# Attention with the scores and the maxima in two row halves of TensorE

### What does this kernel compute?

```python
b, s, d = x.shape          # 2, 2048, 256
h, hd = (H, d // H)        # 16, 16
scale = 1.0 / np.sqrt(hd).astype(np.float32)
qkv = (x @ qkv_w + qkv_b).reshape(b, s, 3, h, hd)
q, k, v = (qkv[:, :, 0], qkv[:, :, 1], qkv[:, :, 2])
logits = jnp.einsum('bqhd,bkhd->bhqk', q, k)
causal_mask = jnp.triu(jnp.ones((s, s), bool), 1)
logits = jnp.where(causal_mask, -jnp.inf, logits) * scale
att = jax.nn.softmax(logits, axis=-1)
out = jnp.einsum('bhqk,bkhd->bqhd', att, v).reshape(b, s, d)
return out @ out_w + out_b
```

### What was edited?

q and k are stacked twice, in rows 0 to 47 for the maxima and in rows 64 to 113 for the scores, where rows 112 and 113 hold the maxima; each half is loaded by its own DMAs, and the stacks are two deep instead of three. A score tile now follows its head's tile for the maxima by 52 tiles. Eight pairs of tiles for the maxima are reduced by one VectorE instruction over two banks (1,024 columns). The maxima of a head are turned, split and sent once a head; the turned maxima and the sums take turns with the maxima in the ring of three ps_m banks. The products with V run in ten rounds a head, in which each of the four column groups works on a list of tiles of its own, into two banks of ps_o, and the sums pick the chunks apart with a larger selection matrix. The diagonal score tiles are no longer masked on TensorE: they are computed from the diagonal's first column on, and GpSimd sets the upper triangle of their exponentials to zero. For the maxima the mask is added in two products of 64 rows. The loop over heads is written out. The longer runs of removed lines are left out of the diff; they stand in the kernel above.

```diff
@@ -47,11 +47,15 @@
-    c[:, C_MASK_QK:C_MASK_QK + P] = np.where(i[None, :] > i[:, None], MASKED, 0)
-    c[:, C_MASK_KQ:C_MASK_KQ + P] = MASKED
-    c[:, C_MASK_KQ + P:C_MASK_KQ + 2 * P] = np.where(i[:, None] > i[None, :], MASKED, 0)
+    for half in range(2):
+        row = half * HALF + i[:HALF]
+        c[:HALF, C_HALF + half * P:][:, :P] = row[:, None] == i[None, :]
+        c[:HALF, C_HALF + (2 + half) * P:][:, :P] = np.where(i[None, :] > row[:, None], MASKED, 0)
     for j in range(HD + 1):
-        c[i % 32 == j, C_SEL + j] = 1
+        for col, (bank_a, bank_b) in enumerate(((3, None), (2, None), (1, 2), (0, 3))):
+            c[32 * col + j, C_SEL + bank_a * SELW + j] = 1
+            if bank_b is not None:
@@ -421,31 +424,66 @@
...
+SLOT_TILES = [[(3, kt) for kt in range(6, 16)],
+              [(2, kt) for kt in range(2, 12)],
+              [(2, 0), (2, 1)] + [(1, kt) for kt in range(8)],
+              [(3, kt) for kt in range(6)] + [(0, kt) for kt in range(4)]]
+NROUND = 10
+IN_B = {2: 2, 3: 6}
+NT = 4 * NROUND
+def score_tile(s):
+    c, kt = SLOT_TILES[s % TPC][s // TPC]
+    return c, kt, max(kt - c * TPC, 0) * P
+MAX_COLS = [(i, i // TPC, i % TPC + 1) for w in (2, 1, 0, 3) for i in range(w, SEQ // P, TPC)]
+MAX_PIECES = ([(i, c, w * P) for i, c, w in MAX_COLS]
+          + [piece for a, b in zip(((12, 2), (13, 2), (14, 2), (15, 2), (4, 0), (5, 0), (6, 0), (7, 0)),
+                                   (12, 13, 14, 15, 8, 9, 10, 11))
+             for piece in ((a[0], a[1], CT), (b, 0, 2 * CT))])
+NP = len(MAX_PIECES)
+TURN_BEFORE, FIN_BEFORE = 3, 21
+RING_AT, TURN_RING, FIN_RING = [], None, None
+for x in range(NP):
+    taken = sum((w + CT - 1) // CT for _, _, w in MAX_PIECES[:x]) + (x >= TURN_BEFORE) + (x >= FIN_BEFORE)
+    RING_AT.append(taken)
+TURN_RING = RING_AT[TURN_BEFORE] - 1
+FIN_RING = RING_AT[FIN_BEFORE] - 1
+PER_RING = 42
+BANKS = 3
...
+CHUNK_AFTER, LOW_AFTER, NORMAL_AFTER = 0, 3, 20
+LAG = NT + 12
 HEADS = BATCH * H
 STACK = 3 * HD
-MROW = 96
+MROW = STACK
+HEIGHT = STACK + 2
+ROWS = 64
 SCALE = HD ** -0.5
 def batch_head(n):
     return n // H, n % H
+def ring_freed(n, ring):
+    n, ring = n + ring // PER_RING, ring % PER_RING
+    whole = n * NP + min(max(n - 2, 0), HEADS)
+    if ring == FIN_RING:
+        return whole + (NORMAL_AFTER + 1) * (n < HEADS) + 1 if n >= 2 else 0
+    if ring == TURN_RING or not 0 <= n < HEADS:
+        return 0
+    x = max(y for y in range(NP) if RING_AT[y] <= ring)
+    return whole + x + 1 + (n >= 2 and x > NORMAL_AFTER)
 def phase_attention(nc, top, g):
...
-        q_st = [sb(f"q_stack{u}", [P, SEQ], FR) for u in range(3)]
-        k_st = [sb(f"k_stack{u}", [P, SEQ], FR) for u in range(3)]
+        q_st = [sb(f"q_stack{u}", [P, SEQ], FR) for u in range(2)]
+        k_st = [sb(f"k_stack{u}", [P, SEQ], FR) for u in range(2)]
...
-        maxes = sb("maxes", [P, SEQ // P, 4])
+        maxes = sb("maxes", [P, 2, SEQ // P, 4])
         mx = sb("mx", [P, SEQ // P])
-        mh = sb("mh", [TPC, 4, P], FR)
-        ml = sb("ml", [TPC, 4, P], FR)
+        mh = sb("mh", [SEQ // P, P], FR)
...
...
+        ps_m = pb("ps_m", [P, BANKS, CT])
+        ps_s = pb("ps_s", [P, BANKS, CT])
+        ps_o = pb("ps_o", [P, 2, CT])
...
+        def load_stacks(sp, n, base, done):
             b, h = batch_head(n)
...
+            rows_q, rows_k = slice(h * HD, (h + 1) * HD), slice(h * HD + D, (h + 1) * HD + D)
+            t = slice(b * SEQ, (b + 1) * SEQ)
+            for part, (q_src, k_src) in enumerate(((g.q_k_hi, g.q_k_hi), (g.q_k_hi, g.q_k_lo), (g.q_k_lo, g.q_k_hi))):
+                rows = slice(base + part * HD, base + (part + 1) * HD)
+                sp.dma_start(q_st[n % 2][rows, :].bitcast(F32), q_src[rows_q, t]).then_inc(done, 16)
+                sp.dma_start(k_st[n % 2][rows, :].bitcast(F32), k_src[rows_k, t]).then_inc(done, 16)
...
             def _(sp):
+                load_stacks(sp, 0, 0, a_in[0])
+                load_stacks(sp, 1, 0, a_in[1])
...
+                load_stacks(sp, 0, ROWS, b_in[0])
+                load_stacks(sp, 1, ROWS, b_in[1])
+                for n in range(1, HEADS + 1):
+                    if n + 1 < HEADS:
+                        sp.wait_ge(max_ps, n * NP + START)
+                        load_stacks(sp, n + 1, 0, a_in[(n + 1) % 2])
+                    sp.wait_ge(m_lo, n + START)
+                    for r, part in ((MROW, mh), (MROW + 1, ml)):
+                        sp.dma_start(q_st[(n - 1) % 2][ROWS + r:ROWS + r + 1, :].bitcast(F32)
+                                     .rearrange("o (t p) -> o t p", p=P), part[:, :].bitcast(F32)).then_inc(mrow_in, 16)
+                    if 2 <= n < HEADS:
+                        sp.wait_ge(s_ps, (n - 1) * NT + START)
+                        load_stacks(sp, n, ROWS, b_in[n % 2])
+                sp.wait_ge(mrow_in, HEADS * 32 + START)
...
+                zero = pool.to_reg(0.0)
+                def stage_v(n):
                     b, h = batch_head(n)
+                    if n >= 3:
+                        pool.wait_ge(pv_done, (n - 2) * NROUND + START)
+                    pool.tensor_copy(v_st[n % 3][:, :, 0:HD],
+                                     g.v[:, b * (SEQ // P):(b + 1) * (SEQ // P), h * HD:(h + 1) * HD]).then_inc(v_in, 1)
+                pool.wait_ge(init, 6 + START)
+                stage_v(0)
+                stage_v(1)
+                for n in range(HEADS):
+                    if n + 2 < HEADS:
+                        stage_v(n + 2)
+                    for s in range(NT):
+                        c, kt, q0 = score_tile(s)
+                        if kt >= c * TPC:
+                            diag = probs[:, s % (2 * TPC), q0:q0 + P]
+                            pool.wait_ge(p_ready, n * NT + s + 1 + START)
+                            pool.affine_select(diag, diag, [[1, P]], ALU.is_ge, zero, base=0, channel_multiplier=-1)\
+                                .then_inc(p_causal, 1)
             @block.vector
...
+                def maximum(n, x):
+                    i, c, w = MAX_PIECES[x]
+                    bank = RING_AT[x] % BANKS
+                    dve.wait_ge(max_ps, n * NP + x + 1 + START)
+                    whole = ps_m[:, bank, 0:w] if w <= CT else ps_m[:, bank:bank + 2, :].rearrange("p a b -> p (a b)")
+                    dve.reduce_max(maxes[:, n % 2, i, c:c + 1], whole, AX.X).then_inc(ring_free, 1)
+                def all_chunks(n):
+                    dve.wait_ge(ring_free, ring_freed(n, PER_RING - 1) + START)
+                    dve.reduce_max(mx[:, :], maxes[:, n % 2, :, :], AX.X).then_inc(chunk_max, 1)
+                def low(n):
+                    dve.wait_ge(m_hi, n + 1 + START)
+                    dve.scalar_tensor_tensor(out=ml[:, :], in0=ps_m[0:SEQ // P, TURN_RING % BANKS, 0:P], scalar=-1.0,
+                                             in1=mh[:, :].bitcast(F32), op0=ALU.mult, op1=ALU.subtract)\
+                       .then_inc(m_lo, 1)
+                fin = ps_m[:, FIN_RING % BANKS, 0:SEQ // P * SELW].rearrange("p (t w) -> p t w", w=SELW)
...
+                for n in range(HEADS):
+                    for x in range(NP):
+                        maximum(n, x)
+                        if x == CHUNK_AFTER and n >= 1:
+                            all_chunks(n - 1)
+                        if x == LOW_AFTER and n >= 1:
+                            low(n - 1)
+                        if x == NORMAL_AFTER and n >= 2:
+                            reciprocals(n - 2)
+                            normalise(n - 2)
...
             @block.scalar
...
+                def high(n):
+                    act.wait_ge(m_turned, n + 1 + START)
+                    if n:
+                        act.wait_ge(mrow_in, n * 32 + START)
+                    act.activation(mh[:, :], ps_m[0:SEQ // P, TURN_RING % BANKS, 0:P], ACT.Copy, scale=-1.0)\
+                       .then_inc(m_hi, 1)
+                def exp(n, s):
+                    t = n * NT + s
+                    q0 = score_tile(s)[2]
+                    if s % TPC == 0 and t >= 2 * TPC:
+                        act.wait_ge(pv_done, t // TPC - 1 + START)
+                    act.wait_ge(s_ps, t + 1 + START)
+                    act.activation(probs[:, t % (2 * TPC), q0:], ps_s[:, t % BANKS, q0:], ACT.Exp, scale=SCALE)\
                        .then_inc(p_ready, 1)
...
+                def copy_b(n):
+                    act.wait_ge(pv_done, n * NROUND + IN_B[3] + START)
+                    if n:
+                        act.wait_ge(fin_ps, n + START)
+                    act.activation(o_sb[ROWS:P, 1, :], ps_o[ROWS:P, 1, :], ACT.Copy).then_inc(o_copied, 1)
+                def copy_a(n):
+                    act.wait_ge(pv_done, (n + 1) * NROUND + START)
+                    act.activation(o_sb[:, 0, :], ps_o[:, 0, :], ACT.Copy).then_inc(o_copied, 1)
...
+                high(0)
+                for n in range(HEADS):
+                    for s in range(NT):
```

(183 more changed lines are left out.)

187 lines of the change are left out of this document (25 added, 162 removed).

### What did one profiled run look like?

How to read it: one execution, slowest core, us unless ns; L and a number is a source line. 1 busy time by engine, 2 the same in 40 slices (tenths; PEclk the granted TensorE clock), 3 DMA queues, 4 the chain that set the end, 5 groups by cost and what they waited for, 6 DMA issues and landing times. The chain is left out here.

```text
span 2992.9 us, 57536 instructions
## 1 busy us (share of the span) xinstructions
PE 2648.5 (88%) x17048; PEld 1967.6 (66%) x17048; DVE 1863.1 (62%) x3330; ACT 1468.1 (49%) x2810; POOL 471.2 (16%) x417
## 2 busy tenths in 40 slices
PE   6699999999999999985786488859999999999999
PEld 5555555555555555544674274848899999999988
DVE  5576666666666666636765456454666666666664
ACT  3356666666666666653443111123566666666632
POOL 0100000000000000003766417254000000000062
PEclk9789999999999999997797689679999999999999
DMA  4511111111111111110000200423355555555541
GB/s 158 162 23 23 22 22 22 22 22 22 22 22 22 22 22 22 22 34 29 14 14 7 28 0 0 176 76 113 119 183 184 182 183 183 183 183 183 187 147 60
DMA packets 149179, 233.85 MB, mean 78 GB/s; under 512 B 14278, under 2 KB 94336, under 8 KB 145816
## 3 DMA queue, kind: packets, MB, share of 16 engines
q1 hardware_dynamic: 132264, 205.23, 23.8%
q0 software_dynamic: 6144, 16.79, 1.8%
q10 hardware_dynamic: 10608, 10.23, 1.0%
HBM read 171.32 MB, written 49.81 MB: 74 GB/s over the span
## 5 line engine op out<-in xcount | busy, mean ns | idle before, releaser
L595 DVE TENSOR_REDUCE maxes<-ps_m 128x1 f32<-128x512 f32 (+3 forms) x1280 | 732.6, 601 | 383.9 <-PE ps_m L702 196.7
L659 ACT ACTIVATE probs<-ps_s 128x512 f32<-128x512 f32 (+1 forms) x1280 | 644.5, 549 | 446.9 <-PE ps_s L719 217.0
L719 PE MATMUL ps_s<-q_stack,k_stack 128*128 128x512 f32 (+1 forms) x1280 | 550.2, 433 | 4.9 <-ACT probs L659 4.7
L699 PE MATMUL ps_m<-k_stack,q_stack 96*128 96x512 f32 (+3 forms) x1280 | 513.7, 405 | 25.5 <-DMA k_stack<-q_k_hi 25.1
L719 PEld LDWEIGHTS ps_s<-q_stack,k_stack 128*128 128x128 f32 x1280 | 245.9, 193 | 295.9 <-ACT probs L659 254.6
L735 PE MATMUL ps_o<-probs,v_stack 128*32 128x512 f32 (+1 forms) x2560 | 339.3, 562 | 0.5 <-ACT probs L659 0.5
L148 PE MATMUL ex_ps_y<-moe_dnh,moe_hh 128*128 128x256 f32 x880 | 257.7, 293 | 48.9 <-DVE moe_hl L2023 48.6
L699 PEld LDWEIGHTS ps_m<-k_stack,q_stack 96*128 96x128 f32 x1280 | 253.5, 198 | 49.6 <-issue 25.3
L2139 ACT ACTIVATE moe_silu<-ex_ps_g 128x512 f32<-128x512 f32 (+1 forms) x259 | 137.2, 530 | 296.5 <-PE ex_ps_u L150 179.8
L149 PE MATMUL ex_ps_y<-moe_dnl,moe_hh 128*128 128x256 f32 x880 | 249.3, 283 | 0.0
L150 PE MATMUL ex_ps_y<-moe_dnh,moe_hl 128*128 128x256 f32 x880 | 249.3, 283 | 0.0
(11 more groups left out here) (246 smaller groups left out, 5223.7 us busy)
## 6 DMA issues: line engine op xcount, KB each, us to landing
moe_up<-in_w_up SPq DMA_DIRECT2D x123, 512.0 KB, 5.8
moe_dn<-in_w_down SPq DMA_DIRECT2D x41, 896.0 KB
moe_up<-in_w_up SPq DMA_DIRECT2D x41, 362.0 KB, 4.1
slots_in<-moe_zero SPq DMA_DIRECT2D x39, 256.0 KB, 2.0
moe_rows<-slots_in SPq DMA_DIRECT2D x39, 256.0 KB, 6.5
slots_out<-moe_y ACTq DMA_DIRECT2D x39, 256.0 KB, 4.3
q_k_hi<-qkh SPq DMA_DIRECT2D x8, 1024.0 KB, 4.2
q_k_lo<-qkl SPq DMA_DIRECT2D x8, 1024.0 KB, 6.4
```

The source lines that it names most:

```text
L595: dve.reduce_max(maxes[:, i, c:c + 1], ps_m[:, (u + x) % 3, 0:w], AX.X).then_inc(max_used, PER_MAX)
L659: act.activation(probs[:, t % (2 * TPC), q0:], ps_s[:, (u + t) % 3, q0:], ACT.Exp, scale=SCALE)\
L699: mm = pe.matmul(ps_m[:, (u + x) % 3, 0:w], q_st[u][0:MROW, i * P:(i + 1) * P], k_st[u][0:MROW, c * CT:c * CT + w], start=True, stop=not d ...
L719: mm = pe.matmul(out[:, q0:], k_st[u][:, kt * P:(kt + 1) * P], q_st[u][:, c * CT + q0:(c + 1) * CT], start=True, stop=diag < 0)
```

### How fast was the old version?

| | |
|---|---|
| time, three runs | 3001.64 us median (2997.54 to 3002.05) |
| profiled execution | 2995.15 us, span 2992.9 us |
| TensorE (PE) busy | 2648.5 us, 88% |
| TensorE weight loads (PEld) busy | 1967.6 us, 66% |
| VectorE (DVE) busy | 1863.1 us, 62% |
| ScalarE (ACT) busy | 1468.1 us, 49% |
| GpSimd (POOL) busy | 471.2 us, 16% |
| VectorE L595, the maxima, x1280 | 732.6 us busy, 383.9 us idle before |
| ScalarE L659, the exponentials, x1280 | 644.5 us busy, 446.9 us idle before |
| PE L719, the scores, x1280 | 550.2 us busy |
| PE L699, the scores for the maxima, x1280 | 513.7 us busy |
| PE L735, products with V, x2560 records | 339.3 us busy |

### What was predicted before the run?

VectorE was to set the pace at 22 to 24 us a head; with waits, 27.5 instead of 36.6 us. 32 heads x 9.1 us is 291 us, so 3001.6 - 291 gives about 2710 us, range 2630 to 2850.

### What happened to the run time?

New time over old: 1.0125, so slower.

The changed kernel took 3061.73 us (median of 14 runs, 3013.09 to 3138.67) against 3001.37 us before (14 runs, 2997.54 to 3003.46). The ratio given with the result is 1.0125, 95% interval 1.0097 to 1.0153; it leaves out the runs that lie more than 1.5% above the fastest (the six that are left have a median of 3040.14 us), so it is a lower figure than that of the medians, 3061.73 / 3001.37 = 1.020. The spread itself is new: it follows TensorE's granted clock from run to run, from 3013.09 us at a mean clock of 0.881 to 3138.67 us at 0.826. The profiled execution, 3073.93 us at 0.854, is near the median.

The account below looks back on a forecast made before the run.

Parts of the forecast that it names:

- A head takes 36.6 us, TensorE sets it: Attention, kernel before: TensorE is busy 199 of every 200 us at full clock, and a head takes 36.6 us.
- That the two row halves would run side by side: TensorE in attention: score and maxima tiles in upper and lower rows overlap, 19 us a head becoming some 10.
- TensorE comes to about 23 us a head: TensorE in attention: overlapping tiles, products at 8.6 instead of 9.9 us and sums minus 1.7 us give about 23 us.
- 33 us without the overlap: If the row halves did not overlap: TensorE about 33 us a head, time near 2890 us; no chance of its own.
- VectorE then sets the pace, 22 to 24 us a head: VectorE in attention: eight double, eight single and sixteen diagonal maxima with small operations take 22 to 24 us a head.
- I allow 3 to 4 us for these waits, 27.5 us a head: Waits on double maxima's banks, ScalarE and the row of maxima: 3 to 4 us, so 27.5 us a head.
- That everything was priced at full clock: Attention: the terms came from rows at full clock, with no term for a loss of TensorE's clock.
- The rival of slow GpSimd masks: Each of 16 triangles a head waits for GpSimd, 1.5 us each: head 40 us, 3110 us in all; slower 0.04.
- The row of maxima, which queues behind a 786 KB load: TensorE waits for the row of maxima behind that load; counted within the 3 to 4 us of waits a head.

### Why was the prediction wrong?

The main cause of the measured outcome is TensorE's granted clock. The change cut the rows that the score products contract over from 96 and 128 to 48 and 50, side by side, and over 240 to 1,100 us the granted clock fell from 1.00 (2.4 GHz) to a mean of 0.79, with stretches at 0.50 (1.2 GHz). With nothing changed but zeros that fill each half up to 64 rows, the clock was 0.99 and the kernel took 2929.67 us instead of 3061.73: 132 us, more than the 60 us by which the changed kernel is slower than before. The changed kernel's times spread widely, but its fastest run, 3013.09 us, is still 72 us above the slowest with the zeros, 2940.79. The second cause is the maxima that are taken over two banks at once: with these alone undone the kernel took 2902.77 us, 159 us less, since that took off waits and, the rows being few, clock loss too (0.87 instead of 0.79). Either repair alone makes the change a gain; both together give 2829.04 us.

- **"A head takes 36.6 us, TensorE sets it"** held for the kernel before: TensorE was busy 199 of 200 us.
- **That the two row halves would run side by side** was right: where neither waits for a bank, score tile and maxima's tile start within 0.01 us of each other, and at full clock such pairs follow in 0.23 to 0.34 us, where the two took 0.48 us before. With q and k in one half again and 96 and 128 rows, TensorE was busy for 35.7 us a head; side by side it is 26.4. These 9.3 us are the saving that was forecast.
- **"TensorE comes to about 23 us a head"**, less than VectorE's time, was low even at full clock: it was busy for 26.2 to 26.7 us a head in every variant that ran with the halves side by side at clock 1.00. A group of four pairs and one product group took 2.63 us and not 1.95, with VectorE cut down to 10 us a head, some of it waits for banks. The forecast's "33 us without the overlap" was low by about the same: 35.7 us busy, 39.0 us for the head, and 3149.04 us where 2890 was forecast.
- **"VectorE then sets the pace, 22 to 24 us a head"** was right as to its work, 22.7 us.
- **"I allow 3 to 4 us for these waits, 27.5 us a head"**, on top of VectorE's work, is the first step that failed: with the clock held by zeros a head took 32.9 us, 10 us more than VectorE's work. Full-clock heads took 32.3 to 33.6 us with the double maxima, 29.4 to 29.9 with single ones, and 28.6 with maxima of 128 columns. So the double maxima alone cost 3 us a head. The prediction names the two of three banks that a double one holds, but not that the product group of 0.99 us falls between the release and the refill, so that TensorE waits 1.08 us and then VectorE 1.42 us.
- **That everything was priced at full clock** is the second, and without it the change would still have been a gain. All terms came from rows at clock 1.00, and the loss of clock stood at nothing. Heads of the changed kernel took 33.3 us at clock 0.97 and 46.1 us at 0.58, 37.9 us on average; filled up to 64 rows a half they took 32.9. So the way from 27.5 to 37.9 us a head is about 5.4 us that a head takes longer even with the clock held, by the waits just told, and 5.0 us of clock: 32 x 10.4 = 333 us of the 352 us by which the forecast missed.
- **The rival of slow GpSimd masks** played no part: a triangle took 293 ns, and TensorE waited 0.8 us for them in the whole execution. The row of maxima, which queues behind a 786 KB load, cost at most 5.1 us in 600 us, 0.3 us a head; with single maxima, where less else is waited for, it was 15.1 us in 600, 0.8 us a head.

What took the clock was not idle time by itself. With q and k in one half only, in 48 and 50 rows, TensorE was busy for 59.2 of 59.5 us of a head and had clock 0.50 nearly throughout; the same kernel with zeros up to 96 and 128 rows had 0.96 and was 587 us faster, 3149.04 against 3735.99 us. And with both halves filled up, TensorE kept 1.00 from 400 to 600 us while it was idle for a fifth of the time. The Trainium skill, "TensorE: Matmul & The Clock Gate", section "What's actually happening", says that the clock is set by how busy the engine has been recently. These runs show that time with an instruction in the array isn't enough of a measure: how many rows it contracts over counts too. What idle time does besides isn't settled. Undoing the double maxima raised the mean clock from 0.79 to 0.87 at 48 and 50 rows, but lowered it from 0.99 to 0.96 with both halves filled up, though TensorE was idle for less time in both cases (one profiled execution of each).

What stays open: why single heads still fall to 0.88 or 0.89 in variants that are at 1.00 otherwise, also with all rows filled. Nor did a run use a row count between 50 and 64: whether the clock follows the number of rows step by step, or falls for some other property of the products over 48 and 50 rows, wasn't told apart.

### What carries over to other kernels?

When a change makes TensorE's products shorter, narrower or side by side, price it at both clock levels, and look whether the kernel before fills rows with zeros: that padding can be what holds the clock. Here zeros up to 64 rows a half cost no instruction on TensorE and were worth 132 us, or 74 us once the double maxima were gone: repairs that touch the same wait or the same clock don't add up, so measure them together too. Where two engines exchange banks, count whether the largest work item leaves the other engine a bank to work on while the in-order queue has something long in between: the eight wider reductions saved VectorE 0.2 us a head (22.7 against 22.9) and cost 3 us.

### What did the runs show of the hardware that I had not expected?

- Zero rows count for the clock: 48 and 50 rows, 0.51 over 240 to 1,100 us; the same instructions over 96 and 128 rows, half of them or more zeros, 0.96.
- TensorE was busy for 99.5% of the time and stayed at 1.2 GHz for heads on end (48 and 50 rows), and was busy for 81% and stayed at 2.4 GHz (both halves filled up, 400 to 600 us).
- The changed kernel is no longer steady: its 14 runs spread over 126 us (4%), those of the kernel before over 6 us, and the time follows the mean clock, 0.826 to 0.881. Few rows alone don't do that: with q and k in one half, 48 and 50 rows, four runs lay within 11 us.
- At clock 0.50 the product group over four column tiles took 1.87 us instead of 0.99, a ratio of 1.9.
